# Grouped-query attention: a new order of the projections, the copies and the output bank

**Trace summary.** The page is one execution under the profiler, slowest core; times in us unless marked ns, Lnnn a source line. Parts: engine busy times, 40 slices in busy tenths (PEclk is TensorE's granted clock), DMA queues, the critical chain, the costliest instruction groups (busy, mean ns, idle before and its releaser), DMA issues. The chain is left out here.

```text
span 1728.3 us, 30199 instructions
## 1 busy us (share of the span) xinstructions
PE 1417.8 (82%) x8343; PEld 898.2 (52%) x8344; DVE 1120.6 (65%) x2588; ACT 776.4 (45%) x2320; POOL 579.8 (34%) x548
## 2 busy tenths in 40 slices
PE   4999995667669878889979999987982799987993
PEld 2556653345534343565456666554651566664662
DVE  3888886788658846223647989965336688854224
ACT  2666763344430035221107777723430688832331
POOL 2112320788567322662011111004435200002661
PEclk9999998899879878999989999988996799966997
DMA  7000000500010031686210000412442000411224
GB/s 262 8 18 9 9 4 32 167 0 0 1 49 0 1 94 55 205 250 216 74 32 11 9 9 9 150 59 67 129 106 82 31 25 24 161 41 49 83 84 159
DMA packets 84521, 119.92 MB, mean 69 GB/s; under 512 B 9693, under 2 KB 64800, under 8 KB 83936
## 3 DMA queue, kind: packets, MB, share of 16 engines
q1 hardware_dynamic: 73840, 90.97, 16.4%
q0 software_dynamic: 10608, 28.07, 5.6%
HBM read 87.54 MB, written 32.38 MB: 69 GB/s over the span
## 5 line engine op out<-in xcount | busy, mean ns | idle before, releaser
L598 ACT ACTIVATE l0a_prob<-l0a_ps_s,l0a_neg_max 128x128 f32<-128x128 f32 x512 | 141.0, 422 | 80.7 <-DVE l0a_neg_max L463 80.7
L598 ACT ACTIVATE l2a_prob<-l2a_ps_s,l2a_neg_max 128x128 f32<-128x128 f32 x512 | 140.9, 424 | 54.9 <-DVE l2a_neg_max L463 54.9
L953 ACT ACTIVATE l3a_prob<-l3a_ps_s,l3a_neg_max 128x256 f32<-128x256 f32 x256 | 104.5, 482 | 30.6 <-DVE l3a_neg_max L876 29.2
L196 POOL TENSOR_TENSOR ln_rstd<-ln_var_eps,minus_half 128x16 f32<-128x16 f32 x8 | 23.4, 2921 | 261.3 <-POOLq L160 234.8
L463 DVE TENSOR_REDUCE l0a_neg_max<-l0a_ps_s 128x4 f32<-128x512 f32 x128 | 81.9, 683 | 32.2 <-PE l0a_ps_s L691 32.2
L398 POOL TENSOR_TENSOR l2a_k_head<-l2a_kT,head_of_row 128x512 f32<-128x512 f32 x32 | 32.6, 1041 | 178.2 <-ACT l2a_kT L579 178.2
L463 DVE TENSOR_REDUCE l2a_neg_max<-l2a_ps_s 128x4 f32<-128x512 f32 x128 | 82.1, 683 | 13.5 <-PE l2a_ps_s L691 13.4
L876 DVE TENSOR_REDUCE l3a_neg_max<-l3a_ps_s 128x2 f32<-128x512 f32 x128 | 84.2, 682 | 8.4 <-PE l3a_ps_s L1004 8.0
L1566 PE MATMUL l1a_ps_y<-l1a_kv,l1a_tap 128*128 128x512 f32 x192 | 85.7, 610 | 3.7 <-POOL l1a_kv L1538 3.7
L471 DVE COPY l2a_probT<-l2a_ps_t 128x512 f32<-128x512 f32 x128 | 82.1, 683 | 4.4 <-PE l2a_ps_t L700 4.3
L471 DVE COPY l0a_probT<-l0a_ps_t 128x512 f32<-128x512 f32 x128 | 82.1, 684 | 3.9 <-PE l0a_ps_t L700 3.8
(11 more groups left out here) (461 smaller groups left out, 3626.1 us busy)
## 6 DMA issues: line engine op xcount, KB each, us to landing
l1f_w_gu<-in_l1f_w_gu SPq DMA_DIRECT2D x32, 352.0 KB
expert_results<-zeros SPq DMA_DIRECT2D x1, 8320.0 KB, 27.0
l1f_got<-expert_results SPq DMA_DIRECT2D x16, 512.0 KB, 4.1
expert_results<-l2f_y_sb SPq DMA_DIRECT2D x47, 128.0 KB, 1.7
l1f_w_d<-in_l1f_w_d SPq DMA_DIRECT2D x32, 176.0 KB
l2f_w_gu_all<-in_l2f_w_gu SPq DMA_DIRECT2D x1, 4096.0 KB, 14.6
l3f_w_gu_all<-in_l3f_w_gu SPq DMA_DIRECT2D x1, 4096.0 KB, 13.6
l3f_got<-expert_results SPq DMA_DIRECT2D x16, 256.0 KB, 5.5
```

The lines of the kernel that those rows point to most:

```text
L598: last = act.activation(prob[4 * c + j][:, r * P:r * P + P], ps_s[j][:, r * P:r * P + P], ACT.Exp, bias=neg_max[:, j, r:r + 1])
L953: last = act.activation(prob[4 * c + j][:, m * D:m * D + D], ps_s[j][:, m * D:m * D + D], ACT.Exp, bias=neg_max[:, j, m:m + 1])
```

**Old kernel.**

| | us |
|---|---|
| median of the three timed runs | 1719.8 |
| profiled execution, whole | 1730.12 |
| profiled execution, span | 1728.3 |
| PE busy in the span | 1417.8 (82%) |
| DVE busy | 1120.6 (65%) |
| ACT busy | 776.4 (45%) |
| POOL busy | 579.8 (34%) |

**Reference program.**

```
q = X @ Wq.T + bq                 # X: layer norm of x, 128 x 256 a batch
k = encoder_output @ Wk.T + bk    # 8 groups of width 8: 64 columns
v = encoder_output @ Wv.T + bv    # 64 columns
q = q.reshape(b, LQ, G, HPG, HD).transpose(0, 2, 3, 1, 4)    # 32 heads, 4 a group
k = k.reshape(b, LKV, G, HD).transpose(0, 2, 1, 3)
v = v.reshape(b, LKV, G, HD).transpose(0, 2, 1, 3)
scores = jnp.einsum('bgrqd,bgkd->bgrqk', q, k) / jnp.sqrt(jnp.float32(HD))
scores = jnp.where(causal_mask[None, None, None, :, :], -jnp.inf, scores)
scores = jnp.where(padding_mask[:, None, None, None, :], -jnp.inf, scores)
w = jax.nn.softmax(scores, axis=-1)
out = jnp.einsum('bgrqk,bgkd->bgrqd', w, v)
out = out.reshape(b, H, LQ, HD).transpose(0, 2, 1, 3).reshape(b, LQ, HID)
return out @ Wo.T + bo            # added to x
```

**Modification.**

- Keys and values come from one product: `project_kv` multiplies the context by 128 columns (64 of values, 64 of keys) and leaves them turned, in four records. ACT's `copy_kv` copies them. The values are turned back by one transpose (`turn_v`), and ACT's `copy_v` puts them in place. The keys go to a DRAM tensor and come back with each row repeated four times (`keep_k`, `load_k` on SP), then POOL spreads them as before; `head_of_row` now marks rows modulo four, and the host lays out the columns of Wq and the rows of Wo to fit.
- Queries are projected half a batch ahead, the normalised rows and the joint product two batches ahead; the output product moves a batch later.
- ACT's copies stand in two groups, behind the four exponentials of each half. Two of the eight copies of turned probabilities, (0, 3) and (1, 1), move from DVE to ACT (`by_act`), with semaphores of their own (`t_done_v`, `t_done_a`).
- Both halves' `weigh_values` go to one bank: the values of the second half are laid 16 columns further (`V_STEP`), the product accumulates on the first half's, and copy, turn and division of the output are made once a batch.
- The masks of `l0a` are issued one at a time between PE's other steps, those of the next batch's first half in the second half.
- `load_ahead` is cut into eight parts, one behind each of the first eight batches; DVE's sums move to batches 2 to 4, the passes of `quantise` to batches 9 to 13, two in each.

The core of the diff:

```diff
+def load_ahead(core, sp, b):
+
+    if b < 3:
+        for half in range(2):
+            sp.dma_start(core.ffn_raw[b][:, half * FF:half * FF + FF],
+                         core.dram[("l0f_wg", "l0f_wu", "l0f_wd")[b]][:, half * FF:half * FF + FF]).then_inc(core.ffn_in[b], 16)
+    elif b == 3:
+        sp.dma_start(core.had[:, :], core.dram["had"]).then_inc(core.had_in, 16)
+        sp.dma_start(core.skip[:, :], core.dram["skip"].rearrange("(p a) -> p a", a=1)).then_inc(core.conv_in, 16)
+    elif b < 4 + KC:
+        sp.dma_start(core.ctxT[:, b - 4, :, :], core.dram["ctxT"][:, :, b - 4, :].rearrange("b p t -> p b t"))\
           .then_inc(core.conv_in, 16)
-    sp.dma_start(core.taps[:, :, :], core.dram["l1a_taps"]).then_inc(core.conv_in, 16)
-    sp.dma_start(core.skip[:, :], core.dram["skip"].rearrange("(p a) -> p a", a=1)).then_inc(core.conv_in, 16)
-
+    elif b < 8:
+        part = slice((b - 6) * 8, (b - 6) * 8 + 8)
+        sp.dma_start(core.taps[:, part, :], core.dram["l1a_taps"][:, part, :]).then_inc(core.conv_in, 16)
...
             sum_done, scale_done = (sem(n) for n in ("sum_done", "scale_done"))
         block = st.enter_context(nc.Block())
+
+
+        by_act = ((0, 3), (1, 1))
+
+        def copies(b, c, j):
+            to = [n for n in itertools.product(range(2), range(4)) if n <= (c, j)]
+            on_act = sum(n in by_act for n in to)
+            return b * (8 - len(by_act)) + len(to) - on_act, b * len(by_act) + on_act
...
+            def keep_k(b, u):
+                sp.wait_ge(kv_done, b + 1)
+                sp.dma_start(core.k_rows[bass.ds(b, 1)].rearrange("a g t -> (a g) t"), kvT[u][G * HD:P, :])\
+                  .then_inc(k_out, 16)
+
+            def load_k(b, u):
+                sp.wait_ge(k_out, b * 16 + 16)
+                if after(b, 2):
+                    sp.wait_ge(k_spread, b * 2 - 2)
+                for c in range(KC):
+                    rows = core.k_rows[bass.ds(b, 1), c * 32:c * 32 + 32, :].rearrange("a g t -> (a g) t")
+                    sp.dma_start(kT[u][:, c, :], rows.unsqueeze(1).broadcast_to([32, R, P])).then_inc(k_in[u], 16)
+
+            def turn(b, u):
+                keep_k(b, u)
+                if ahead(b, 2):
+                    load_ctx(b + 2, u)
+                load_k(b, u)
...
+            for b in range(B):
+                if b == 7:
+                    sp.wait_ge(sum_done, 6)
+                    sp.dma_start(core.w_sums[:, :], core.w_sum[:, :]).then_inc(core.sums_out, 16)
+                turn(b, b % 2)
+                if b == 7:
+                    sp.wait_ge(core.sums_out, 16)
+                    sp.dma_start(core.w_all[:, :, :].rearrange("p q n -> p (q n)"),
+                                 core.w_sums.rearrange("q n -> (q n)").partition_broadcast(P)).then_inc(core.sums_in, 16)
+                load_ahead(core, sp, b)
...
+                    for step in range(2 * b - 18, 2 * b - 16):
+                        if 0 <= step < 9:
+                            quantise(step)
...
-                values(b, u)
-                if ahead(b, 1):
-                    xn_of(b + 1)
+                if ahead(b, 2):
+                    xn_of(b + 2)
                 find_max(b, 0, 0)
                 find_max(b, 0, 1)
+                if after(b, 3):
+                    take_y(b - 3)
+                find_max(b, 0, 2)
                 if after(b, 2):
-                    weigh(b - 2, u, 1)
-                find_max(b, 0, 2)
+                    weigh(b - 2, u)
                 find_max(b, 0, 3)
                 if after(b, 1):
                     copy_probT(b - 1, 1, 0)
-                    copy_probT(b - 1, 1, 1)
+                if after(b, 3):
+                    add_to_x(b - 3)
+                if masked and isinstance(b, int) and 2 <= b <= 4:
+                    sum_weights(b - 2, 0)
+                if after(b, 1):
+                    copy_probT(b - 1, 1, 2)
+                find_max(b, 1, 0)
                 if after(b, 2):
                     copy_attnT(b - 2)
-                if after(b, 1):
-                    copy_probT(b - 1, 1, 2)
-                    copy_probT(b - 1, 1, 3)
-                if after(b, 2):
-                    take_y(b - 2)
-                if masked and isinstance(b, int):
-                    if 1 <= b <= 3:
-                        sum_weights(b - 1, 0)
-                    elif b == 5:
-                        mean_weights()
-                find_max(b, 1, 0)
                 find_max(b, 1, 1)
                 if after(b, 1):
-                    weigh(b - 1, 1 - u, 0)
+                    copy_probT(b - 1, 1, 3)
                 find_max(b, 1, 2)
+                copy_probT(b, 0, 0)
                 find_max(b, 1, 3)
-                copy_probT(b, 0, 0)
                 copy_probT(b, 0, 1)
-                if after(b, 2):
-                    add_to_x(b - 2)
                 copy_probT(b, 0, 2)
-                copy_probT(b, 0, 3)
...
             def batch(b, u):
-                exps(b, 0, 0)
-                exps(b, 0, 1)
-                if ahead(b, 1):
-                    copy_k(b + 1)
-                exps(b, 0, 2)
-                exps(b, 0, 3)
-                if after(b, 1):
-                    copy_o(b - 1, 0)
-                exps(b, 1, 0)
-                exps(b, 1, 1)
-                if ahead(b, 1):
-                    copy_xnT(b + 1)
-                exps(b, 1, 2)
-                exps(b, 1, 3)
+                exps(b, 0)
                 if ahead(b, 1):
                     copy_q(b + 1, 1 - u)
+                copy_v(b, u)
                 if after(b, 1):
-                    copy_o(b - 1, 1)
-
+                    copy_probT(b - 1, 1, 1)
+                exps(b, 1)
+                if after(b, 1):
+                    copy_o(b - 1)
+                if ahead(b, 2):
+                    copy_xnT(b + 2)
+                    copy_kv(b + 2, u)
+                copy_probT(b, 0, 3)
...
+            def project_kv(b, u):
+                pe.wait_ge(ctx_in[u], (b - u) * 8 + 16)
+                for c in range(KC):
+                    last = pe.matmul(ps_io[:, D:D + P], wkv[:, c, :], ctxT[u][:, c, :], start=(c == 0), stop=(c == KC - 1))
+                last.then_inc(kv_put, 1)
+
+            def turn_v(b, u):
+                pe.wait_ge(kv_done, min(b + 2, B) if isinstance(b, int) else b + 2)
+                if after(b, 3):
+                    pe.wait_ge(y_read, b - 2)
+                pe.transpose(ps_io[:, 0:P], kvT[u][:, :], core.ident[:, :]).then_inc(v_put, 1)
...
             def weigh_values(b, c, u):
-                pe.wait_ge(t_done, b * G + 4 * c + 4)
+                on_dve, on_act = copies(b, c, 3)
+                pe.wait_ge(t_done_v, on_dve)
+                pe.wait_ge(t_done_a, on_act)
                 if c == 0:
                     pe.wait_ge(v_done, b + 1)
-                if c or after(b, 1):
-                    pe.wait_ge(attn_done, b * 2 + c)
+                    if after(b, 1):
+                        pe.wait_ge(attn_done, b)
                 for j in range(4):
-                    last = pe.matmul(ps_o[32 * j:32 * j + 32, :], v_aug[u][:, 4 * c + j, :], probT[4 * c + j][:, :],
-                                     start=True, stop=True)
+                    last = pe.matmul(ps_o[32 * j:32 * j + 32, :], v_aug[u][:, c * P + 32 * j:c * P + 32 * j + 32],
+                                     probT[4 * c + j][:, :], start=(c == 0), stop=(c == KC - 1))
                 last.then_inc(pv_put, 1)
...
             def batch(b, u):
-                masks(b, 0, u)
                 scores(b, 0, u)
+                if after(b, 3):
+                    project_out(b - 3)
                 if after(b, 2):
-                    turn_o(b - 2, 1)
-                if ahead(b, 1):
-                    project_k(b + 1, 1 - u)
+                    turn_o(b - 2)
                 if after(b, 1):
                     turn_prob(b - 1, 1, 0)
                     turn_prob(b - 1, 1, 1)
+                masks(b, 1, u, 0)
+                turn_v(b, u)
+                if ahead(b, 1):
+                    project_q(b + 1)
+                masks(b, 1, u, 1)
+                if after(b, 1):
                     weigh_values(b - 1, 0, 1 - u)
+                masks(b, 1, u, 2)
+                if after(b, 1):
+                    turn_prob(b - 1, 1, 2)
+                masks(b, 1, u, 3)
+                scores(b, 1, u)
                 if after(b, 2):
                     turn_attn(b - 2, u)
                 if after(b, 1):
-                    turn_prob(b - 1, 1, 2)
                     turn_prob(b - 1, 1, 3)
-                if after(b, 2):
-                    project_out(b - 2)
-                masks(b, 1, u)
-                scores(b, 1, u)
-                if after(b, 1):
-                    turn_o(b - 1, 0)
+                turn_prob(b, 0, 0)
                 if ahead(b, 1):
-                    turn_xn(b + 1)
-                turn_prob(b, 0, 0)
+                    masks(b + 1, 0, 1 - u, 0)
```

(23 more changed lines are left out.)

331 lines of the change are left out of this document (154 added, 177 removed).

**Estimate beforehand.** PE was taken as the bound, DVE close behind. Gains of 23.6 us (l2a), 20.9 (l0a) and 4 (ends), less 1 (starts), give 47.5: 1730.1 becomes 1682.6, times 0.994 is 1673; range 1648 to 1706.

**After the run.** Faster: a run takes 2.8% less time than it did.

The changed kernel takes 1672.3 us (median of ten runs, 1668.1 to 1691.4) where the kernel before took 1721.3 in the same session: a ratio of 0.9719, interval 0.968 to 0.9759. The forecast was 1673. Its profiled execution took 1669.7 us (span 1667.9, clock 0.924) against 1730.1.

What follows compares the result with a forecast made beforehand.

Steps and rivals of the forecast that it cites:

- the masks' full price: In l0a before, two rounds of masks at 0.96 us add almost their whole length, taken as sign of a PE bound.
- The sum: Total gain over both stages: 23.6 us in l2a, 20.9 in l0a, ends 4, starts -1, so 47.5.
- the factor 0.994: Median of the runs, 1719.8 us, over the profiled 1730.1; it turns the profiled forecast 1682.6 into 1673.
- The walk of l2a: New order of an l2a batch followed step by step from its first scores: period 12.4 us against 13.97.
- The walk of l0a: New order of an l0a batch with interleaved masks, PE idle 0.85 us ahead of one: period 14.3 us against 15.69.
- Ends and starts: Both stages: the drain saves 2 us a stage; the starts cost 1 us in all.
- Keys: The keys' way through DRAM takes 6.3 to 9.9 us, hidden within the 11.2 us available.
- The fourth rival's rule: Keys late every batch: period at least their way plus 1.2 us; some 1740; chance 0.10 with other ways to lose.
- POOL beside DVE: POOL may stretch DVE's SBUF operations; costed at nothing, as a rival 0.8 us in 30 batches, 1696, chance 0.22.
- The first rival: Every wait is covered: floors of 11.6 us a batch in l2a and 13.4 in l0a; 1647; chance 0.13.
- The second rival: PE waits for ACT's grouped copies behind 16 exponentials, some 1.5 us a batch, nothing won: 1720; chance 0.07.
- Signs: Expected in the profile after: ACT's waits under 1 us a half, PE idle 0.85 ahead of l0a's first mask.

Runs made afterwards that it cites:

- Experiment 9: The kernel before, in its old order, with three quarters of the key product and half of the query product left out: 1710.0 us, ratio 0.9895.
- experiment 1: The changed kernel with the query product of both attentions made twice, 0.90 us more PE work in a batch's first half: 1695.3 us, ratio 0.9837.
- experiment 8: The changed kernel with ACT's two copies of probabilities given back to DVE, which then does all eight: 1693.9 us.
- experiment 5: The changed kernel with two copies from DRAM to DRAM added between the store and load of the keys: 1687.4 us.
- experiment 6: The changed kernel with four copies from DRAM to DRAM added between the store and load of the keys: 1740.2 us.
- experiment 4: The changed kernel with l0a's masks for the next batch's first half each one place later in PE's order: 1670.2 us.
- experiment 7: The changed kernel with five more POOL passes over SBUF in each batch of l2a, between the second maximum and the spread: 1679.9 us.
- after: The changed kernel as it is, with no further edit: 1672.3 us; 1676.9 us when run again beside later variants.
- both improvements: Number 11: the changed kernel with l0a's masks one place later and the copy of the turned output on ACT: 1668.2 us.
- experiment 10: The changed kernel with the copy of the turned output moved from DVE to ACT, ahead of the second half's exponentials: 1671.3 us.
- experiment 3: The changed kernel with two neighbouring DVE operations exchanged, a copy of turned probabilities going ahead of the second half's last maximum: 1688.1 us.

**Why the prediction was right, and where it was not.**

**The bound of the kernel before was misread.** The forecast said that PE is the bound and that the masks' full price shows it. Experiment 9 took 1.13 us of PE work a batch away and l2a's period fell by 0.1, l0a's by 0.45. That the masks add their whole length does not tell the two apart: they stand right ahead of the scores, so that a chain from scores to scores would grow by them too. A busy share of 96% was taken as a bound, where each half was also closed by steps that hand from PE to ACT or DVE and at once back; only l0a's second half was PE's. The sum went right all the same, since it was not the removed work but the difference between the old period and a walk through the new order. In the new order PE's work does count one for one (experiment 1). With 0.90 of it put back the stages stand at 13.50 and 14.94, against some 14.0 and 15.54 before. So of 1.4 to 1.5 us won in a steady batch, the order with the other 0.39 us of PE gives 0.5 to 0.6, and removed work, which the order made count, gives the rest. Of the order, the copies on ACT were tested alone (experiment 8); what the one output bank and the queries half a batch ahead are worth by themselves is open.

**The time came out closer than its terms.** The two stages gave 51.7 us where the sum has 47.5: 4.3 more in l0a's batches, 2.2 less in l2a's, 2.8 more at the ends and 0.7 less at the starts. The other stages ahead of the last gave back 3.6, and the last stage's 12.3 stand in the place of the 10 us that the factor 0.994 took off. A median within 1 us of the forecast is luck; l2a's walk and the hidden keys are not.

**The walk of l2a** put the second scores at 6.05, the first maximum at 7.2, the freeing copy's end at 11.8 and the period at 12.4; measured 6.03, 7.18, 11.8 and 12.6. The missing 0.2 has a place. The lengths of the halves, first and second, of batches 8 to 14:

```
6.24 6.41 | 6.03 6.55 | 6.24 6.41 | 6.02 6.55 | 6.25 6.41 | 6.02 6.41 | 6.04 6.48
```

The loop holds two batches, an even and an odd one, up to batch 13. At each turn the half ahead of it takes 0.14 more and the half behind it 0.21; where the loop ends, after 13, neither is there, and a batch takes 12.43. The walk has no term for it. The 15 batches gave 21.4 us, forecast 23.6.

**The walk of l0a** was a little long: second scores at 6.84 (forecast 7.0), idle PE 0.78 (0.85), 4.04 us from mask to scores (4.17); 14.05 a batch, forecast 14.3. The 15 batches gave 25.2 us instead of 20.9, and 22.4 of them are steady batches (15.54 to 14.05). Of the other 2.8, 1.7 was lost in one batch of the kernel before: its first half took 9.47 us instead of 7.80, since the normalise of the earlier trace rows was stretched beside POOL's scaling. In the changed kernel no scaling pass meets a normalise. The forecast had read that row, and its sum has no term for the meeting that goes away.

**Ends and starts.** The drain from the last half's scores gave 2.0 and 2.6 us (2 forecast). The last batch's first half gave 1.3 and 0.9, which no term had. The starts cost 1.3 and 0.4 where 1 in all was taken: the keys' two trips, and in l0a a table load of 1.28 us on ACT ahead of the joint copy. In all 51.7 against 47.5.

**Keys.** The way was bounded by 6.3 and 9.9 us and is 5.8 and 6.2, just under: hidden, as experiment 5 shows with 10. The fourth rival's rule holds for a batch that waits, with a price that it did not have, the low clock behind the wait (experiment 6): at 14.7 us the keys make the changed kernel no faster than before.

**POOL beside DVE** was costed at nothing. In l2a that is right by a hair: the add to x starts 0.2 to 0.6 us ahead of the spread. In l0a they do meet in eleven batches and the add takes 0.46 to 0.78, in a half where PE is on the path and DVE is not. The mechanism, near its forecast price, waits behind any change that moves either by a few tenths (experiments 4, 7, 8).

The Trainium skill (SBUF — State Buffer, section "SBUF: two separate sides") says that GpSimd and a VectorE operation with two SBUF inputs take one port pair in turn, for a whole instruction each. The trace agrees: where the add took 1.24 and 1.08 us (experiment 4) and 0.58 (after), it began 0.08, 0.24 and 0.75 us behind the start of a spread instruction, and each time it ended 0.28 us after that instruction. The spread's second instruction, behind it, then took 1.22 us instead of 1.04.

**The first rival**, nothing waits, had 11.6 and 13.4 as its floor for l2a and l0a; the changed kernel stands at 12.6 and 14.05, and with both improvements at 12.36 and 13.56.

**The second rival**, ACT's grouped copies, has no wait in the trace, and without them the kernel is slower (experiment 8).

**Signs.** ACT's waits are under 1 us a half in l2a, but 1.3 and 1.5 in l0a, where PE and not ACT sets the pace. PE idles ahead of the first mask, and does not wait for the spread. In l2a PE does wait for DVE's copies, 6.1 us in all, as the walk has it.

**What to carry to other kernels.**

An engine busy for 96% of a stretch need not be its bound: take work from it, and if the period stays, look at the hand-overs between engines. Here inputs had to be made a half or a batch ahead before most of the removed work counted. Where a walk says which engine closes each half, take an operation off that engine's row (experiment 10); exchanging two operations inside the row only moved what is late (experiment 3). A wait of PE can cost more than its length: in experiment 6 a wait of 3.2 us was followed by a half that was 2.7 us longer at the low clock.

**What the runs showed of the hardware.**

- DVE's add of two SBUF operands, begun while a POOL instruction of 1.04 us ran, ended 0.28 us after that instruction and took 0.46 to 1.32 us instead of 0.43; the POOL instruction behind it took some 1.22 (after, experiments 4, 7 and 8). The normalise of the earlier trace rows ended 0.14 us after POOL's scaling. DVE's operations on PSUM and its one-input statistics were not stretched beside POOL (experiment 7).
- A turn of the engines' loops cost 0.35 us in l2a, and in l0a 0.26 once PE had no hole left there to hide it (experiments 4, 11).
- A copy of 32 KB within DRAM, with issue and wait, added 2.0 to 2.1 us to a chain; store and load of the keys together take some 5 us from the end of ACT's copy.
- The same stretch of the last stage ran at a granted clock of 0.50 in some executions and 0.71 to 0.77 in others; in the two profiles laid side by side PE's work ahead of it was the same.
- In experiment 6 the granted clock was 0.50 for 6.8 us behind five waits of PE for the keys in l2a (2.3 to 3.3 us) and for 3.4 us behind two others; eight records of scores took 2.31 us instead of 1.14 there.
